# A transformer block with graph attention: attention loops rolled up, two GpSimd waits removed

## What was changed

In attention, TURN falls from 32 pairs to 8, and ScalarE, TensorE and VectorE each run 8 steps written out, then a loop of three passes over 128 steps, then the 120 steps that are left. In the loop the wait values are worked out from the loop's register. Before this LAST was 0 and every `i` a constant 0. In the projections and in the MLP one wait of GpSimd is removed, so that its weight splits no longer wait for VectorE's first activation splits.

```diff
--- before.py
+++ after.py
@@ -838,7 +838,6 @@
                 pool.tensor_tensor(rstd[:], ve[:], half[:], ALU.pow).then_inc(rstd_ready, 1)
 
             rstds(0)
-            pool.wait_ge(x_split, GT + 2)
             pool.wait_ge(w_in, 16)
             one = ones[:].to_broadcast([P, INNER])
             for c in range(KC):
@@ -999,9 +998,9 @@
     STEPS = 2 * (S // P)
     QB = 4
     NP = B * PAIRS
-    TURN = NP
+    TURN = 8
     TS = TURN * STEPS
-    LAST = 0
+    LAST = NP // TURN - 1
     LAST2 = NP // 2 - 1
     SK = S // 2
     HALF = [slice(0, D1), slice(D1, P)]
@@ -1188,8 +1187,13 @@
             act.sem_inc(t_out[0], 1)
             exp(0, 0)
             exp(1, 1)
-            for k in range(0, TS, 2):
+            for k in range(0, 2 * QB, 2):
                 pair_step(0, k)
+            with act.Fori(0, LAST) as i:
+                for k in range(2 * QB, TS + 2 * QB, 2):
+                    pair_step(i, k)
+            for k in range(2 * QB, TS, 2):
+                pair_step(LAST, k)
 
         @block.tensor
         def _(pe):
@@ -1255,8 +1259,13 @@
             pe.sem_inc(av_done, 2)
             scores(0, 0)
             scores(0, 1)
-            for k in range(0, TS, 2):
+            for k in range(0, 2 * QB, 2):
                 pair_step(0, k)
+            with pe.Fori(0, LAST) as i:
+                for k in range(2 * QB, TS + 2 * QB, 2):
+                    pair_step(i, k)
+            for k in range(2 * QB, TS, 2):
+                pair_step(LAST, k)
             block_values(LAST, TS)
             block_values(LAST, TS + 2)
 
@@ -1311,8 +1320,13 @@
                 dve.tensor_tensor(kl[0][h][:], raw_k[h][:], kh[0][h][:], ALU.subtract).then_inc(first_split, 1)
             maximum(0, 0)
             maximum(1, 1)
-            for k in range(0, TS, 2):
+            for k in range(0, 2 * QB, 2):
                 pair_step(0, k)
+            with dve.Fori(0, LAST) as i:
+                for k in range(2 * QB, TS + 2 * QB, 2):
+                    pair_step(i, k)
+            for k in range(2 * QB, TS, 2):
+                pair_step(LAST, k)
             output(LAST, TS // QB - 1)
 
 
```

## What the kernel has to compute

```python
mod = jax.nn.silu(c) @ W_mod + b_mod
sh_msa, sc_msa, g_msa, sh_mlp, sc_mlp, g_mlp = jnp.split(mod, 6, axis=-1)
# _attention: qkv = x @ W_qkv; 16 heads of 64; softmax(q k^T * scale) v; @ W_out + b_out
x = x + g_msa * _attention(_modulate(_layernorm(x), sh_msa, sc_msa), W_qkv, W_out, b_out)
# _ff: gelu(x @ W1 + b1) @ W2 + b2
x = x + g_mlp * _ff(_modulate(_layernorm(x), sh_mlp, sc_mlp), W1, b1, W2, b2)
```

## The kernel as it stood

| what | value |
|---|---|
| median of 3 runs | 3240.53 us (3238.03 to 3242.52) |
| profiled execution, its own time | 3242.52 us |
| its span | 3240.4 us |
| TensorE matmul busy | 3084.6 us (95%) |
| VectorE busy | 1904.3 us (59%) |
| ScalarE busy | 1250.9 us (39%) |
| GpSimd busy | 863.8 us (27%) |
| instruction queue q8 | 172 packets, 2.82 MB |

### One profiled run, no edit

How to read it: one execution, slowest core, us unless ns; L and a number is a source line. 1 busy time by engine, 2 the same in 40 slices (tenths; PEclk the granted TensorE clock), 3 DMA queues, 4 the chain that set the end, 5 groups by cost and what they waited for, 6 DMA issues and landing times. The chain is left out here.

```text
span 3240.4 us, 61734 instructions
## 1 busy us (share of the span) xinstructions
PE 3084.6 (95%) x24696; PEld 2441.5 (75%) x24696; DVE 1904.3 (59%) x2802; ACT 1250.9 (39%) x2370; POOL 863.8 (27%) x578
## 2 busy tenths in 40 slices
PE   8969996999999799999999999999896999999999
PEld 5968885888888677777777777777685888888887
DVE  4369996111221288888888888888564333343332
ACT  2123332222222177777777777777002111111111
POOL 1012222100000044354445434446454111111110
PEclk9989998999999899999999999999997999999999
DMA  4543322333333433323333333332563001000100
GB/s 139 181 181 129 102 72 90 104 106 105 100 104 110 114 99 90 99 80 93 94 92 86 87 104 82 87 93 80 207 237 121 1 27 32 26 32 26 33 14 14
DMA packets 196387, 297.25 MB, mean 92 GB/s; under 512 B 27937, under 2 KB 105761, under 8 KB 194103
## 3 DMA queue, kind: packets, MB, share of 16 engines
q1 hardware_dynamic: 182576, 276.54, 27.4%
q0 software_dynamic: 4288, 14.68, 1.3%
q10 hardware_dynamic: 9296, 2.77, 0.4%
HBM read 190.44 MB, written 103.49 MB: 91 GB/s over the span
## 5 line engine op out<-in xcount | busy, mean ns | idle before, releaser
L1267 DVE TENSOR_REDUCE b_nm<-b_ps 128x1 f32<-128x1024 f32 x512 | 601.9, 1217 | 16.3 <-PE b_ps L1208 3.2
L1174 ACT ACTIVATE b_p<-b_ps,b_nm 128x1024 f32<-128x1024 f32 x512 | 565.0, 1113 | 41.2 <-DVE b_nm L1267 41.2
L1237 PE MATMUL b_po<-b_pt,b_v 128*64 128x256 f32 x4096 | 498.3, 385 | 0.8 <-DVE b_pt L1287 0.8
L1179 ACT ACTIVATE b_pt<-b_tp_act 128x512 f32<-128x512 f32 x512 | 308.7, 603 | 304.9 <-PE b_tp_dve L1220 304.9
L1287 DVE COPY b_pt<-b_tp_dve 128x512 f32<-128x512 f32 x512 | 351.5, 686 | 116.9 <-PE b_tp_dve L1220 116.8
L1220 PEld LDWEIGHTS b_tp_act<-ident,b_p 64*128 64x128 f32 x4096 | 312.1, 138 | 129.4 <-issue 100.6
L1237 PEld LDWEIGHTS b_po<-b_pt,b_v 128*64 128x64 f32 x4096 | 271.8, 136 | 128.7 <-ACT b_pt L1179 0.9
L1220 PE MATMUL b_tp_act<-ident,b_p 64*128 64x64 f32 x4096 | 347.7, 225 | 2.4 <-issue 2.4
L1220 PE MATMUL b_tp_dve<-ident,b_p 64*128 64x64 f32 x4096 | 347.5, 225 | 0.0
L1629 ACT ACTIVATE d_ge<-d_pf,d_b 128x512 f32<-128x512 f32 x128 | 88.1, 689 | 598.6 <-PE d_pf L1651 598.6
L1718 DVE CAST d_gh<-d_ge 128x512 fp32r<-128x512 f32 x128 | 68.7, 537 | 421.5 <-ACT d_ge L1629 421.5
(11 more groups left out here) (228 smaller groups left out, 5771.3 us busy)
## 6 DMA issues: line engine op xcount, KB each, us to landing
b_raw_q<-q_t SPq DMA_DIRECT2D x128, 256.0 KB, 4.4
q_t<-p_qk SPq DMA_DIRECT2D x64, 256.0 KB, 2.0
k_t<-p_qk SPq DMA_DIRECT2D x64, 256.0 KB, 2.0
v_n<-p_vs SPq DMA_DIRECT2D x32, 512.0 KB, 3.2
b_raw_k<-k_t SPq DMA_DIRECT2D x128, 128.0 KB, 4.4
b_v<-v_n SPq DMA_DIRECT2D x32, 512.0 KB, 3.9
b_rb<-inv SPq DMA_DIRECT2D x64, 256.0 KB, 3.8
o_t<-b_ot SPq DMA_DIRECT2D x32, 512.0 KB, 2.6
```

The costliest lines, as they stand in the source:

```text
L1174: act.activation(pr[k % 4][:], ps[k % 2][:], ACT.Exp, bias=nm[:, k % 4:k % 4 + 1], accum_out=rs[:, n:n + 1]).then_inc(exp_done, 1)
L1179: act.activation(dst, src, ACT.Copy).then_inc(t_out[0], 1)
L1237: mm = pe.matmul(po[rows, (blk % 2) * 2 * P:(blk % 2 + 1) * 2 * P], vt[u][:, kc, rows], pt[blk % 2][h][:, kc, :], start=(kc == 0), stop=(k ...
L1267: dve.tensor_reduce(nm[:, k % 4:k % 4 + 1], ps[k % 2][:], axis=AX.X, op=ALU.max, negate=True).then_inc(max_done, 1)
```

## Timing with the edit

Slower: a run takes 0.93% more time than it did.

| what | before | after |
|---|---|---|
| median | 3239.94 us (3238.03 to 3242.52, 4 runs) | 3269.29 us (3267.80 to 3274.44, 4 runs) |
| ratio to before | | 1.0093, 95% interval 1.0080 to 1.0105 |
| span of the profiled execution | 3240.4 us | 3268.9 us |
| TensorE busy | 3084.6 us | 3087.5 us |
| instructions | 61734 | 63328 |

The kernel is 29 us slower. TensorE's work is the same 24696 matmuls, so the time is in stretches where it waits or runs at the lower clock. TensorE's first and last matmul of each stage, from the view of single tiles, put the 28.5 us between the two spans in their places. (In the kernel before, attention's first scores come at 1121.3 us and its first VectorE instruction at 1112; the projections run until then, so attention does not begin near 1010 us as said above.)

The account below looks back on a forecast made before the run. In attention TensorE was taken as fully busy (400 of 400 us), with about 13% slack on VectorE. Costs of 14 + 9 + 3 = 26 us, rounded down to 24, gave 3264 us, between 3242 and 3302.

Parts of the forecast that it names:

- Attention's term: Attention stage: loops cost about 14 us, from 2 us for each of three passes and 20 ns for each of 384 looped steps.
- The inference from the MLP's loops: Looped MLP: TensorE is busy 552.67 of 560 us, so jumps and register wait values can hide.
- The MLP's term: MLP start: up to six GpSimd splits each hold one VectorE operation about 2 us; 12 us lost, about 3 back, 9 net.
- The projections' term: Projections' start: GpSimd's 1.89 us operations, no longer waiting, delay one or two VectorE operations; about 3 us lost.
- The strongest way to the other side: Loops cost nothing; w2's rests, 11 us sooner, free VectorE for first gelu splits; about 3235 us; chance of faster 0.07.

## Review

### Why the prediction was right in its sum and off in its terms

**The main cause.** The kernel went from 3239.94 to 3269.29 us, and three costs, none with a return of its size, make up the difference: GpSimd's second-weight splits beside VectorE at the MLP's start (16.3 us lost, 3.5 back), two jumps of the attention loops (11.0 us), and GpSimd's value-weight splits beside VectorE at the projections' start (about 5 us in the profile of the changed kernel, up to 10 in others). Each was undone alone: the MLP's wait alone put back gave 3260.13 us and brought the stretch before the first MLP matmul from 48.4 to 31.7 us; attention alone written out again gave 3261.88 us and brought attention from 1152.3 to 1140.5 us; the projections' wait alone put back brought that stage's start to 18.9 us from 25.7, at 3266.18 us.

The stretches of the two traces add up to the whole difference of 28.5 us; the medians do not show it so sharply. Undone one at a time, the MLP's wait, the loops and the projections' wait gave back 9.2, 7.4 and 3.1 us, 19.7 of the 29.4. A part of the gap is the projections' start, which was 3 us longer in the profiles of the first two of these runs than in the changed kernel's (six VectorE operations held there, for five). The rest of it stays open.

**Direction and sum: right.** 3264 us was forecast, in a range of 3242 to 3302, from 14 us for attention, 9 for the MLP and 3 for the projections. The trace has 11.0, 12.8 and 5.3, with 0.6 less between. So the sum came out by luck in part: attention was put 3 us too high, the MLP 4 and the projections 2 too low. The terms add to 26, and 2 were taken off because part could hide; none of it hid.

**Attention's term: near the mark only because two errors offset each other.** The prediction added 2 us for each of three passes and 20 ns for each of 384 looped steps. Both were mis-sized. Steps cost nothing: in 230 us of loop TensorE did 3098 matmuls, against 3096 written out, although 1594 more instructions were executed in the kernel. A loop of three passes jumps back twice, not three times, and one jump cost 4.8 and the other 6.5 us; leaving the loop cost nothing. With passes half as long, and so six jumps instead of two, attention took 34.9 us more than in the kernel before, so 5.8 each.

**Why a jump costs more than its stop.** At the jump TensorE has no instruction for 3.3 to 3.4 us and no semaphore explains the wait. Then the granted clock is 0.50 (1.2 GHz), read in windows 2 and 4 us long behind the two jumps, and matmuls take 0.63 us a pair for 0.39. The stops are 6.7 of the 11.0 us. With TensorE's attention alone written out, TensorE had no such stop, the granted clock stayed at 1.00 around both jumps, and attention lost 3.7 us; VectorE then stopped for 2.6 us at each of its own jumps. The Trainium skill's page "Runtime: NRT & Kernel Launch", section "Instruction fetch mechanics", says that a taken branch to a target outside the instruction memory's present window must fetch it before going on; the stop of 3.3 us at the jump agrees with it, but no run here shows the fetch itself.

**The inference from the MLP's loops: wrong for attention.** The prediction took from the looped MLP, where TensorE is busy 552.67 of 560 us, that jumps can hide, and also named this as the way to a faster kernel. In the MLP TensorE shows no wait for issue, with loops that jump in the same way. In attention nothing hid it. That the MLP's TensorE has more queued work that waits for no other engine is an argument; no run tested it.

**The MLP's term: right mechanism, too small.** The prediction had six of GpSimd's splits of the second MLP weight each hold one VectorE operation by 2 us: 12 lost, 3 back. Measured: all eight met one, and eight operations were held by 2.0 to 2.2 us each, 16.7 together, on a chain that sets TensorE's first matmul, so 16.3 lost and 3.5 back. The mis-sized part is the count: the chain, held by six, lasted long enough for the last two to start before its end. In the Trainium skill's page "SBUF — State Buffer", section "Who interferes with whom", the port pair that VectorE shares with GpSimd is said to be held for a whole instruction while the other engine blocks, where VectorE runs a copy, a cast or a tensor_scalar in one of its two-port modes, or reads two SBUF inputs against a GpSimd operation that reads SBUF. The trace agrees: a cast of 0.41 us took 2.56 beside a 128x1024 GpSimd operation and, in the run with GpSimd's operations cut in half, 1.48 beside one of 128x512.

**The projections' term: right mechanism, too small.** One or two VectorE operations were to be delayed for 3 us. In the changed kernel's profile five were held, each taking over 2 us in place of 0.4 to 0.7, and the stage's start grew from 19.6 to 25.7 us. Of the five other profiles without this wait one has four held and 24.6 us, the others six held and 28.0 to 29.0 us, so the mis-sized part is the count here too.

**The strongest way to the other side: did not come.** It let the loops cost nothing and the earlier splits of the second MLP weight free the gelu phase. The second half is true (the first subtraction behind the gelu went from 2.73 to 0.69 us), but it was worth 3.5 us and was paid for with 16.3.

### What to carry to other kernels

GpSimd work on SBUF should be kept off VectorE's critical chains even if GpSimd is idle: price it as nearly one GpSimd operation's length for each VectorE cast, normalisation or two-input operation that meets one (2.0 to 2.2 us for GpSimd operations of 2.4 us here), and count all that will meet, since the slowed chain meets more. Cutting GpSimd's operations smaller lowers the price of one meeting but brings more of them. Where engines wait on each other every few microseconds, count taken jumps, not looped steps: here a jump cost 5.5 to 5.8 us in the mean and 384 steps with register waits nothing.

### What the runs showed of the hardware that I had not expected

- Wait values from registers were free in a stage with 2.2 us a step: the pace inside the loop equals that of the written-out code to 0.1%.
- A jump stops TensorE for 3.3 to 3.8 us and VectorE for 2.6 us, and TensorE's granted clock is 0.50 behind each of its eight jumps in the changed kernel and in the one with six jumps, so that a jump costs more than its stop. Where TensorE did not jump, the clock stayed at 1.00.
- Looping did not lessen the instruction traffic: queues q8 and q14 moved 2.92 and 0.58 MB, against 2.82 and 0.44 written out.
- GpSimd pays too: eight 128x1024 splits took 20.01 us and sixteen 128x512 ones, meeting VectorE more often, 27.35. Each piece grew with the VectorE operation that it met.
